# Delta layer of a two-layer model: head of the next pair moved to earlier slots, work dealt from VectorE and ScalarE to GpSimd, and M's transpose made by transposing instead of by a third Gram product

## The chip, the cores and the metric

The program runs on one core of one Trainium2 chip. The time is the device time of one launch in microseconds (us), and smaller is better. The profile is of one execution; its stretches are given in us from the start of the span.

## What is computed

The reference is a model of two layers on 16 sequences of 256 tokens of 128 values, all in float32. Layer 0 (a Mamba block with a Fourier branch, and a mixture of experts) is untouched. Layer 1 adds to its input an attention-like part with a delta rule, and a feed-forward part whose operands are rounded to FP4:

```python
q = silu(_depthwise_causal_conv(x @ Wq, conv_q))
k = silu(_depthwise_causal_conv(x @ Wk, conv_k))
v = silu(_depthwise_causal_conv(x @ Wv, conv_v))
beta = jax.nn.sigmoid(x @ Wb)
q, k, v = (_l2norm(hs(q)), _l2norm(hs(k)), hs(v))   # 4 heads of 32
# delta rule, per token:
kS = jnp.einsum('bhk,bhkv->bhv', k_t, S)
delta = (v_t - kS) * b_t[..., None]
S = S + jnp.einsum('bhk,bhv->bhkv', k_t, delta)
o_t = jnp.einsum('bhk,bhkv->bhv', q_t, S)
# then RMS norm, @ Wo, + x, layer norm * ln_g + ln_b
gate = fp4_linear(x, w_gate); y = fp4_linear(x, w_up)
return fp4_linear(jax.nn.silu(gate) * y, w_down)
```

## The kernel before

The change is inside `layer1` (line 1342 on), which takes 890 us at the end of the program. It has no scheduler: each engine has its own program, written as functions of a slot number, and the order is a table, `AT`, with `CONV`, `XQ` and `HQ` beside it.

The work is done in 8 **turns**, one for each pair of sequences. A turn `i` has 16 **slots**. Each engine runs, in every slot, `main(i)` (the delta rule of pair i), `tail(i - 1)` (norm, output projection, layer norm of the pair before), `feed(i)` (the FP4 feed-forward of pair i) and `head(i + 1)` (projections, convolution, norms and transposes of the pair after). Slots 0 to 7 are chunk 0 (the first 128 tokens of both sequences, s = 0 and 1), slots 8 to 15 chunk 1.

`main`, slot 0 of a chunk: TensorE makes Gram products of 128x512 for the two sequences: M in `bank[A]`, the transpose of M in `bank[C]` (both L1468 and L1469, with block-diagonal keys `bd` as the moving operand), and the masked query product PT (L1476). ScalarE copies M out; VectorE starts X and its transpose XT from M and from `bank[C]` (`grow`, L1793) and masks PT (L1807). Slots 1 to 6 are six **levels** that invert a triangular matrix by doubling: XT·M into `bank[A]` and a transpose of XT (L1491), ScalarE copies QT and X (L1639), QT·X, and VectorE grows XT from the result (L1793; L1816 in the last). Each level waits for the one before. Slot 7: D from XT (ScalarE copies it), then the output from PT and D, and in chunk 0 the state S, which VectorE masks (L1825) and for which the Gram products of slot 8 wait. ScalarE resets X and XT to the identity with four copies of 128x512.

`head`: projections in slot 7 (three of 128x512, and beta), convolution on VectorE in slots 7, 8 and 9 (L1926, L1928), transposes to tokens in slot 11 (L1588), squares in slot 12, norms and products with beta in slot 13 (L1944 to L1947), transposes to features in slot 14 (L1596). ScalarE copies these out and then builds `bd` with eight copies of 32x384 (`heads(i, 0)`, for chunk 0; `heads(i, 1)`, for chunk 1, follows in slot 1 of the pair's own turn).

`feed`: VectorE rounds x in slots 0 to 3 and h in slots 6 to 13 in 13 pieces (`fp4`, L1868 to L1891), the gate and up products are in slots 5 and 6, the transposes of h in slot 12 (L1562), the down product in slot 13. `tail`: slots 0 to 5, ending on VectorE with three steps of 128x512 (L1855 to L1857) that apply gain and offset and add to `acc`.

VectorE's own steps are chained by a semaphore (`link`). GpSimd does nothing here but three memsets at the start (L1446 to L1448), for which TensorE and ScalarE wait. SyncE loads the input of the next pair once beta is made, and stores a pair once `res_added` has come.

```python
NPAIR, ROW, G = B // 2, 2 * L, 4
NL, H = NLEV - 1, P // 2
SLOTS = 2 * (NL + 2)
```

## Time and profile before

| what | value |
| --- | --- |
| median of 3 runs (2699.68 to 2703.22) | 2703.06 us |
| the profiled execution's own time | 2701.67 us |
| its span | 2699.8 us |
| busy in the span: TensorE, VectorE, ScalarE, GpSimd | 79%, 70%, 47%, 34% |
| layer 1's first turn begins | 1809.3 us |
| mean of the six middle turns (1911.16 to 2576.83) | 110.9 us |

### The profile page before, as it was taken

The page shows a single profiled execution, that of the slowest core. Times are in us where ns is not written, and L with a number is a line of the kernel's source. Part 1 is how long each engine was busy: PE and PEld are TensorE (multiplying, and loading weights), DVE is VectorE, ACT ScalarE, POOL GpSimd, SP SyncE. Part 2 cuts the span into 40 slices and gives each one's busy share as a digit, 9 for nine tenths or more (in the row PEclk, how much of TensorE's full clock was granted, in tenths as well). Part 3 has the DMA queues.
Part 4 walks back from the last instruction along what each step waited for, and adds up shares of the span by engine and source line. Part 5 has one row for each costly group of instructions (what it writes and reads, how often), then busy time and mean ns, then how long its engine had stood idle before and what let it go on. Part 6 is the DMA issues. An engine that isn't in the chain of part 4 may idle for free. (4 is left out here: it accounts for less than half of the span.)

```text
span 2699.8 us, 26905 instructions
## 1 busy us (share of the span) xinstructions
PE 2129.0 (79%) x8777; PEld 1277.6 (47%) x8777; DVE 1889.8 (70%) x1938; ACT 1256.6 (47%) x2186; POOL 907.8 (34%) x549
## 2 busy tenths in 40 slices
PE   3703869989898998989899893049888898888987
PEld 2302724334343433434343341027776777777776
DVE  5610147988889798797988984866567575675755
ACT  1101455556556555655646541434454444444442
POOL 0053025766666665666756563000000000000000
PEclk7856979999898998989999897559889898898987
DMA  7002332324333333333323231510000000000000
GB/s 265 0 22 64 109 118 103 129 90 142 119 109 121 124 105 111 127 111 116 118 102 139 100 121 38 159 47 13 5 17 19 0 19 8 12 19 0 16 13 4
DMA packets 110228, 206.17 MB, mean 76 GB/s; under 512 B 10488, under 2 KB 87475, under 8 KB 93152
## 3 DMA queue, kind: packets, MB, share of 16 engines
q1 hardware_dynamic: 104288, 195.90, 20.6%
q0 software_dynamic: 5888, 9.61, 1.9%
q8 instruction: 29, 0.48, 0.1%
q14 instruction: 23, 0.19, 0.0%
HBM read 181.72 MB, written 27.26 MB: 77 GB/s over the span
## 5 line engine op out<-in xcount | busy, mean ns | idle before, releaser
L400 POOL TENSOR_TENSOR m_h<-m_h,m_crow 128x1024 f32<-128x1024 f32 x256 | 596.3, 2351 | 431.0 <-DVE m_h L707 251.8
L714 DVE TENSOR_TENSOR_SCAN m_h<-m_dA,m_h 128x1024 f32<-128x1024 f32 x256 | 571.8, 2275 | 162.6 <-ACT m_dA L498 159.4
L644 PE MATMUL m_psY<-m_h,mc_ident 128*128 128x512 f32 x768 | 364.5, 612 | 34.3 <-DVE m_h L720 29.9
L498 ACT ACTIVATE m_dA<-m_delta,m_negA 128x510 f32<-128x510 f32 x512 | 325.1, 678 | 107.4 <-DVE m_h L714 106.6
L707 DVE TENSOR_TENSOR m_h<-m_brow,m_dx 128x2048 f32<-128x2048 f32 x128 | 336.6, 2630 | 5.4 <-PE m_psY L644 5.0
L613 PE MATMUL m_psF<-m_G,mc_wf 128*128 128x512 f32 x640 | 300.6, 617 | 16.1 <-ACT m_Z L509 16.1
L1457 PE MATMUL a_bank<-a_XT,a_M 128*128 128x128 f32 (+1 forms) x1536 | 212.3, 287 | 67.5 <-DVE a_XT L1793 67.5
L644 PEld LDWEIGHTS m_psY<-m_h,mc_ident 128*128 128x128 f32 x768 | 147.7, 194 | 226.7 <-issue 181.1
L1457 PEld LDWEIGHTS a_bank<-a_XT,a_M 128*128 128x128 f32 (+1 forms) x1536 | 191.7, 199 | 89.9 <-DVE a_XT L1793 71.4
L613 PEld LDWEIGHTS m_psF<-m_G,mc_wf 128*128 128x128 f32 x640 | 122.4, 196 | 192.8 <-issue 163.4
L1639 ACT ACTIVATE a_QT<-a_bank 128x256 f32<-128x256 f32 x192 | 74.3, 387 | 260.0 <-PE a_bank L1457 258.6
L1457 PE MATMUL a_bank<-a_QT,a_X 128*128 128x128 f32 (+1 forms) x1536 | 177.8, 269 | 0.0
L1793 DVE COPY_PREDICATED a_XT<-lc_levels,a_bank 128x256 f32<-128x256 int32 x192 | 99.0, 543 | 112.5 <-PE a_bank L1457 108.5
L1457 PEld LDWEIGHTS a_bank<-a_QT,a_X 128*128 128x128 f32 (+1 forms) x1536 | 169.6, 185 | 2.7 <-ACT a_QT L1639 2.7
L600 PE MATMUL m_psG<-m_xnp,mc_wk 128*128 128x512 f32 x256 | 130.6, 657 | 23.3 <-ACT m_u L461 13.0
L613 PE MATMUL m_psF<-mc_dft,m_Z 128*128 128x512 f32 x256 | 116.6, 598 | 1.0 <-ACT m_Z L513 1.0
L613 PE MATMUL m_psF<-mc_dft,m_U 128*128 128x512 f32 x256 | 116.4, 598 | 0.0
L600 PE MATMUL m_psG<-m_u,mc_xp 128*64 128x512 f32 (+1 forms) x128 | 74.2, 710 | 52.7 <-ACT m_dt L463 52.0
L1457 PE MATMUL a_bank<-a_bd,a_fm 128*128 128x512 f32 x192 | 105.9, 710 | 7.2 <-ACT a_wdT L1639 3.7
L933 POOL DMA_INDIRECT slots_scratch<-r_xbuf,r_ibuf x64 | 63.1, 986 | 136.0 <-issue 133.2
L1491 PE MATMUL a_bank<-lc_ident,a_XT 128*128 128x128 f32 x640 | 108.3, 296 | 0.0
L1793 DVE COPY_PREDICATED a_X<-lc_levels,a_M 128x256 f32<-128x256 int32 x32 | 23.6, 737 | 116.0 <-ACT a_M L1639 115.7
(315 smaller groups left out, 3287.6 us busy)
## 6 DMA issues: line engine op xcount, KB each, us to landing
m_brow<-bc_scratch SPq DMA_DIRECT2D x64, 1024.0 KB, 4.9
m_crow<-bc_scratch SPq DMA_DIRECT2D x64, 1024.0 KB, 4.7
cr_convw<-in_convw SPq DMA_DIRECT2D x1, 5120.0 KB, 22.9
e_w<-in_w SPq DMA_DIRECT2D x16, 256.0 KB, 2.9
slots_scratch<-r_zeros SPq DMA_DIRECT2D x1, 2560.0 KB, 9.3
e_xs<-slots_scratch SPq DMA_DIRECT2D x8, 320.0 KB, 4.7
rows_scratch<-e_ys POOLq DMA_DIRECT2D x8, 320.0 KB, 4.6
xrows<-in_x SPq DMA_DIRECT2D x4, 512.0 KB, 5.1
```

Source lines behind the costliest of these rows:

```text
L400: pool.tensor_tensor(hs, hs, crow[:, g % 2, 2 * k:2 * k + 2, :], ALU.mult).then_inc(hc_done, 1)
L498: ins = act.activation(dA[:, e % 2, n, :, 1:], dr, ACT.Exp, scale=negA[:, r, k:k + 1])
L600: mm = pe.matmul(out, lhsT=lhsT, rhs=rhs, start=start, stop=stop)
L613: mm = pe.matmul(psF[:], lhsT=lhsT, rhs=rhs, start=n == 0, stop=n == len(mms) - 1)
L644: mm = pe.matmul(psY[:, c, :], lhsT=ident[:], rhs=turned(h[:, un % NB, n, :]), start=False, stop=un >= 14 and n == last - 1)
L707: dve.tensor_tensor(h[:, un % NB], brow[:, g % 2], dx[:, r, c, :].unsqueeze(1).broadcast_to([P, 4, ROW]), ALU.mult).then_inc(dbu_done, 1)
L714: dve.tensor_tensor_scan(hq, dA[:, k].rearrange("p n s l -> p (n s l)"), hq, 0.0, ALU.mult, ALU.add).then_inc(scan_done, 1)
L933: pool.indirect_dma_start(slots_dram, bass.IndirectOffsetOnAxis(ap=ibuf[:, b, k, n:n + 1], axis=0), xbuf[:, b, n, :], None, bounds_check=N ...
L1457: return pe.matmul(out, lhsT=lhsT, rhs=rhs, start=start, stop=stop, **kw)
L1491: ins = pe.transpose(bank[:, C[s], hd * P:(hd + 1) * P], XT[:, s, hd, :], ident[:])
L1639: return act.activation(out, in_, ACT.Copy)
L1793: return dve.copy_predicated(cols_h(T, 1 << k, t), mask.bitcast(I32), source)
```

## The change

The table of slots is new: projections in slot 1, convolution in 2, 5 and 6, transposes to tokens in 9, squares in 10, norms in 11 and 12, transposes to features in 13; gate and up products in 6 and 7, transposes of h in 14, down product in 15; the tail's layer norm one slot later. The pieces of the FP4 rounding are dealt out anew. What follows D in slots 7 and 15 (output, state) is now in a function `close` that comes after `tail`, `feed` and `head` of that slot.

The Gram product of the transpose is gone. After M is copied out, TensorE transposes its four heads into `bank[C]`.

GpSimd has a program of its own: it resets X and XT (from ScalarE), builds `bd` by multiplying rows of features with a mask, 128x1024 four times a pair (from ScalarE), multiplies v by beta (from VectorE), and does the last three steps of the layer norm (from VectorE). The memset of `bd` is gone.

```diff
-    AT = dict(dve_sq=0, act_rms=1, dve_on=1, pe_oT=2, act_oT=2, pe_y=3, dve_res=3, act_std=4, dve_ln=5, pe_xqT=4,
-              act_xqT=4, pe_gu=5, act_gu=5, dve_gu=5, pe_hT=12, act_hT=13, pe_down=13, dve_down=14, pe_proj=7, act_proj=7,
-              act_silu=10, pe_tok=11, act_tok=12, dve_nsq=12, act_norm=13, dve_norm=13, pe_fm=14, act_fm=14, act_bd=1)
-    CONV = (7, 8, 9)
-    XQ, HQ = {0: 3, 1: 3, 2: 6, 3: 2}, {6: 1, 7: 4, 8: 2, 9: 1, 10: 3, 11: 2, 13: 1}
+    AT = dict(dve_sq=0, act_rms=1, dve_on=1, pe_oT=2, act_oT=2, pe_y=3, dve_res=4, act_std=5, dve_ln=6,
+              pe_xqT=4, act_xqT=4, pe_gu=6, act_gu=6, dve_gu=6, pe_hT=14, act_hT=14, pe_down=15, dve_down=15,
+              pe_proj=1, act_proj=1, act_silu=8, pe_tok=9, act_tok=9, dve_nsq=10, act_norm=11, dve_norm=11, pe_fm=13, act_fm=13)
+    CONV = (2, 5, 6)
+    XQ, HQ = {0: 1, 1: 4, 2: 3, 3: 6}, {7: 1, 8: 2, 9: 3, 10: 1, 11: 2, 12: 2, 13: 3}
...
-                pool.memset(QT[:], 0.0)
-                pool.memset(bd[:], 0.0).then_inc(s_["pads_zeroed"], 1)
+                pool.memset(QT[:], 0.0).then_inc(s_["pads_zeroed"], 1)
...
+                def reset(s):
+                    step()
+                    pool.tensor_copy(X[:, s], over_h(ident[:]))
+                    pool.tensor_copy(XT[:, s], over_h(ident[:])).then_inc(s_["x_reset"], 1)
+
+                def heads(i):
+                    wait("tok_out", 4 * i + 4)
+                    wait("beta_out", 2 * i + 1)
+                    hv = tok[:, :, 2, :].rearrange("p n (h d) -> p n h d", d=AD)
+                    pool.tensor_tensor(hv, hv, beta[:, 0].unsqueeze(3).broadcast_to([P, G, AH, AD]), ALU.mult)
+                    own = masks[:, 1, 0::AD].unsqueeze(1).unsqueeze(3).broadcast_to([P, 2, AH, P])
+                    for ck in range(2):
+                        for s in range(2):
+                            wait("fm_out", 4 * i + 2 * s + ck + 1)
+                            rows = fm[:, 2 * s + ck, 0:2].unsqueeze(2).broadcast_to([P, 2, AH, P])
+                            ins = pool.tensor_tensor(bd[:, ck, s], rows, own, ALU.mult)
+                        ins.then_inc(s_["bd_out"], 1)
+
+                def norm(i):
+                    wait("ln_ready", i + 1)
+                    v = xres[:]
+                    step(pool.tensor_tensor(v, v, over_n(lng_s[:]), ALU.mult))
+                    step(pool.tensor_tensor(v, v, over_n(lnb_s[:]), ALU.add))
+                    pool.tensor_tensor(acc[:], acc[:], v, ALU.add).then_inc(s_["res_added"], 1)
+
+                def turn(i, has_last, has_next):
+                    if has_last:
+                        norm(i - 1)
+                    release(i, 0)
+                    if has_next:
+                        heads(i + 1)
+                    release(i, 1)
+                    clear()
...
-                            mm(bank[:, A[s], :], fm[:, n, 2, :], flat(bd[:, ck, s, 1]))
-                            mm(bank[:, C[s], :], fm[:, n, 1, :], flat(bd[:, ck, s, 2])).then_inc(s_["gram_ready"], 1)
+                            mm(bank[:, A[s], :], fm[:, n, 2, :], flat(bd[:, ck, s, 1])).then_inc(s_["gram_ready"], 1)
...
+                        for s in range(2):
+                            wait("m_out", at(i, ck, s) + 1)
+                            for hd in range(AH):
+                                ins = pe.transpose(bank[:, C[s], hd * P:(hd + 1) * P], M[:, s, hd, :], ident[:])
+                            ins.then_inc(s_["gram_ready"], 1)
...
+                def close(i, slot):
+                    ck, k = divmod(slot, NL + 2)
+                    if k == NL + 1:
                         wait("pt_out", at(i, ck, 0) + 2)
...
-                        for s in range(2):
-                            reset(s)
...
                             grow(0, 0, X[:, s], cols_h(M[:, s], 1, 0))
+                            wait("gram_ready", at(i, ck, 0) * 3 + 4 + s + 1)
                             grow(1, 0, XT[:, s], cols_h(h4(C[s]), 1, 1)).then_inc(s_["x_ready"], 1)
...
-                            dve.tensor_tensor(hd(3), hd(1), bcast(beta[:, 1, n, :], AD), ALU.mult)
-                            ins = dve.tensor_tensor(hd(2), hd(2), bcast(beta[:, 0, n, :], AD), ALU.mult)
+                            ins = dve.tensor_tensor(hd(3), hd(1), bcast(beta[:, 1, n, :], AD), ALU.mult)
```

`release(i, ck)` waits for D of each sequence and calls `reset`; `step` makes GpSimd wait for its own last instruction.

TensorE at the end of a turn, before the change: the transposes to features (L1596), the products of S and R, the output, and behind the branch the Gram products of the next turn.

```order
L1596 MATMUL a_bank<-lc_ident,a_tok 128x128 x12
L1457 MATMUL a_bank<-a_S,a_late 128x128 x2
...
L1457 MATMUL a_bank<-a_R,a_XT 128x32 x4
L1457 MATMUL a_bank<-a_S,a_late 128x128
L1457 MATMUL a_bank<-a_D,a_PT 128x32 x4
L1457 MATMUL a_bank<-a_S,a_late 128x128
L1457 MATMUL a_bank<-a_D,a_PT 128x32 x4
L1625 REGISTER_ALU
L1625 COMPARE_AND_BRANCH
L1457 MATMUL a_bank<-a_bd,a_fm 128x512 x6
L1457 MATMUL a_bank<-a_XT,a_M 128x128 x8
```

The same place now: the transposes of h come first (L1643; those to features are two slots up), and the down product (`a_wdT`) stands between R's products and the output.

```order
L1643 MATMUL a_bank<-lc_ident,a_a 96x128
L1522 MATMUL a_bank<-a_S,a_late 128x128 x2
...
L1522 MATMUL a_bank<-a_R,a_XT 128x32 x4
L1522 MATMUL a_bank<-a_wdT,a_hqT 128x128 x6
...
L1522 MATMUL a_bank<-a_S,a_late 128x128
L1522 MATMUL a_bank<-a_D,a_PT 128x32 x4
...
L1706 COMPARE_AND_BRANCH
L1522 MATMUL a_bank<-a_bd,a_fm 128x512 x4
L1544 MATMUL a_bank<-lc_ident,a_M 128x128 x8
```

Nothing of the head is left between the last level and the next turn, and the Gram products are four with eight transposes of M behind them.

VectorE in slots 6 and 7 now: two steps of h, a convolution, the other two steps of h, the first piece of the rounding of h (L1934 to L1937), and only then S (L1894), before the levels of chunk 1 (L1859).

```order
L1972 TENSOR_TENSOR a_h<-a_g,a_bank 128x352
...
L1992 TENSOR_SCALAR a_qkv<-a_pad,lc_cw 128x512
L1994 SCALAR_TENSOR_TENSOR a_qkv<-a_pad,lc_cw,a_qkv 128x512 x3
...
L1972 TENSOR_TENSOR a_h<-a_g,a_bank 128x352
L1934 TENSOR_REDUCE a_scale<-a_h 128x88
L1935 TENSOR_SCALAR a_scale<-a_scale 128x88
L1936 RECIPROCAL a_rscale<-a_scale 128x88
L1937 TENSOR_SCALAR a_scale<-a_scale 128x88
...
L1894 TENSOR_TENSOR a_S<-a_bank,lc_masks 128x128
```

On TensorE there is now nothing between the output of chunk 0 and the Gram products that wait for S, where the projections stood.

GpSimd in a middle turn, which had no instruction there before:

```order
L1492 TENSOR_TENSOR a_xres<-a_xres,lc_lng 128x512
L1493 TENSOR_TENSOR a_xres<-a_xres,lc_lnb 128x512
L1494 TENSOR_TENSOR a_acc<-a_acc,a_xres 128x512
...
L1473 COPY a_X<-lc_ident 128x512
L1474 COPY a_XT<-lc_ident 128x512
...
L1480 TENSOR_TENSOR a_tok<-a_tok,a_beta 128x4x128
...
L1486 TENSOR_TENSOR a_bd<-a_fm,lc_masks 128x1024
```

The resets of chunk 1 (four copies) stand behind the four products for `bd` on this engine.

## Rows read from the trace of the kernel before

**Rows 1.** Windows by stage: us, busy of PE, PEld, DVE, ACT, POOL, PEclk, DMA
```profile
2243.09:2354.96 111.87, 97.24 (x670) 83.20 (x671) 73.59 (x123) 52.19 (x122) 0.00 (x0) 0.90 0.04 12
2354.96:2464.97 110.01, 96.21 (x671) 82.75 (x671) 73.85 (x123) 52.20 (x122) 0.00 (x0) 0.90 0.04 12
```
**Rows 2.** Waits, the six middle turns: in total us, times, longest
```profile
PE a_bank L1457 <- DVE a_XT L1793: 52.7, 21, 4.9
PE a_bank L1457 <- ACT a_D L1639: 19.5, 7, 2.8
PE a_bank L1596 <- DVE a_acc L1917: 9.2, 6, 1.5
```
**Rows 3.** Timeline of PE, one turn: start, us, what, [idle before it]
```profile
2247.78 8.23 PE L1457 MATMUL a_bank<-a_bd,a_fm 128*128 128x512 f32 x12 [0.37 <-ACT a_o L1639]
...
2262.80 1.26 PE L1457 MATMUL a_bank<-a_XT,a_M 128*128 128x128 f32 x8 [3.22 <-DVE a_XT L1793]
...
2276.11 1.06 PE L1457 MATMUL a_bank<-a_XT,a_M 128*128 128x128 f32 x8
2277.00 0.60 PE L1491 MATMUL a_bank<-lc_ident,a_XT 128*128 128x128 f32 x4
2277.44 1.95 PE L1457 MATMUL a_bank<-a_QT,a_X 128*128 128x128 f32 x16
...
2297.13 2.74 PE L1457 MATMUL a_bank<-a_xT,lc_wqkv 128*128 128x512 f32 x6
...
2300.52 5.40 PE L1457 MATMUL a_bank<-a_bd,a_fm 128*128 128x512 f32 x12
...
2315.60 2.07 PE L1457 MATMUL a_bank<-a_XT,a_M 128*128 128x128 f32 x8 [4.89 <-DVE a_XT L1793]
```
**Rows 4.** Timeline of DVE, then ACT, the same turn
```profile
2286.22 0.69 DVE L1855 TENSOR_TENSOR a_xres<-a_xres,lc_lng 128x512 f32<-128x512 f32 x1
...
2294.45 1.62 DVE L1868 TENSOR_REDUCE a_scale<-a_h 128x88 f32<-128x1408 f32 x1
...
2297.41 0.49 DVE L1825 TENSOR_TENSOR a_S<-a_bank,lc_masks 128x128 f32<-128x128 f32 x2
...
2308.67 3.27 DVE L1882 SCALAR_TENSOR_TENSOR a_lo<-a_a,a_lo 128x1408 f32<-128x1408 f32 x2
...
2350.27 4.24 ACT L1639 ACTIVATE a_bd<-a_fm 32x384 f32<-32x384 f32 x8
```
**Rows 5.** A window behind the idle 4.89 us; columns as in rows 1
```profile
2315.50:2318.00 2.50, 2.40 (x11) 2.40 (x12) 2.37 (x4) 0.29 (x1) 0.00 (x0) 0.50 0.00 0
```
**Rows 6.** Timeline of PE and DVE in the last turn, at the products of slot 8
```profile
2631.29 0.56 DVE L1825 TENSOR_TENSOR a_S<-a_bank,lc_masks 128x128 f32<-128x128 f32 x2
...
2632.00 7.08 PE L1457 MATMUL a_bank<-a_bd,a_fm 128*128 128x512 f32 x12 [0.74 <-DVE a_S L1825]
```
**Rows 7.** Groups of POOL by line and form, whole span: count, busy, mean ns
```profile
L400 POOL TENSOR_TENSOR m_h<-m_h,m_crow 128x1024 f32<-128x1024 f32 x256 | 596.3, 2351 | 431.0 <-DVE m_h L707 251.8 <-DVE m_h L720 178.8
L384 POOL TENSOR_TENSOR m_xtok<-m_xtok,m_outs 128x512 f32<-128x512 f32 x8 | 10.2, 1281 | 22.7 <-ACT m_outs L455 22.5
L1448 POOL MEMSET a_bd<- 128x6144 f32 x1 | 5.2, 5223 | 0.0
L1447 POOL MEMSET a_QT<- 128x1024 f32 x1 | 1.0, 957 | 0.0
```
**Rows 8.** By line: count, duration in ns, least, median, most
```profile
L416 POOL TENSOR_TENSOR m_chosen<-m_chosen,gate x32: 616/2662/2744, 401.0 to 1638.4; 128x256 f32<-128x256 f32 x32
L707 DVE TENSOR_TENSOR m_h<-m_brow,m_dx x128: 2264/2510/4750, 369.9 to 1629.0; 128x2048 f32<-128x2048 f32 x128
L714 DVE TENSOR_TENSOR_SCAN m_h<-m_dA,m_h x256: 2255/2270/2292, 372.6 to 1635.9; 128x1024 f32<-128x1024 f32 x128
```
**Rows 9.** Timeline at the start of the layer
```profile
1764.36 5.16 DVE L1869 TENSOR_SCALAR a_scale<-a_scale 128x48 f32<-128x48 f32 x1
...
1769.58 5.46 PE L1457 MATMUL a_bank<-a_xT,lc_wqkv 128*128 128x512 f32 x6 [11.94 <-POOL a_bd L1448]
```

More of the change, by code:

```diff
@@ L1451, in _ @@
+                wait("consts_loaded", 16 * consts.LOADS)
+                for s in range(2):
+                    reset(s)
+                heads(0)
+                clear()
+                turn(0, False, True)
+                with pool.Fori(1, NPAIR - 1) as i:
+                    turn(i, True, True)
+                turn(NPAIR - 1, True, False)
+                norm(NPAIR - 1)
             @block.tensor
@@ L1472, in main @@
                         else:
-                            wait("proj_out", i * 3 + 6) if not last else wait("hT_out", i * 4)
+                            wait("h_out", i * G + G)
                         for s in range(2):
@@ L1526, in main, with tail @@
                                 mm(bank[:, C[s], P:2 * P], tok[:, n, 1, :], D[:, s, :]).then_inc(s_["s_ready"], 1)
-                def tail(i, slot):
+                def tail(i, slot, has_next=False):
                     if slot == AT["pe_oT"]:
                         wait("on_ready", i + 1)
+                        if has_next:
+                            wait("proj_out", 3 * i + 9)
                         for n in range(G):
@@ L1556, in feed @@
                         wait("hq_ready", i + 1)
-                        if not last:
-                            wait("tok_out", (i + 1) * 4 + 4)
+                        if has_next:
+                            wait("fm_out", (i + 1) * 4 + 4)
                         wait("pt_out", at(i, 1, 0) + 2)
@@ L1591, in head @@
                         wait("keys_ready", i + 1)
-                        if not alone:
-                            wait("down_out", i)
+                        wait("tok_out", i * 4 + 4)
                         for n in range(G):
@@ L1959, in turn @@
                             head(i + 1, slot)
+                        close(i, slot)
                     clear()
```

99 lines of the change are left out of this document (57 added, 42 removed).

## The prediction

> **What bounds the kernel now.** I read the windows by stage first, then the waits of TensorE, then the timeline of one turn, engine by engine. The change touches only the last 936 us, where TensorE is busy for 97 us of a turn of 111 us and VectorE for 74 [rows 1]. So a turn is TensorE's work, plus its idle time, plus what it loses at half clock. The reader should see these three apart:
>
> - Idle. In six turns TensorE waits 52.7 us for a grown XT, 8.8 a turn: 3.22 us at the second level of chunk 0 and 4.89 at that of chunk 1 [rows 2, 3]. There VectorE has masks, squares, rounding or convolution ahead of the grow (one such row is 3.27 us [rows 4]). At the end of a turn it waits 2.77 us for D, which ScalarE copies only behind the eight copies for `bd` (4.24 [rows 4]), and 1.53 us for VectorE ahead of the transposes to features [rows 2]; with two small waits (0.23 for R, 0.37 for o [rows 3]) that is 4.9 us.
> - Clock. PEclk is 0.90 over a turn [rows 1]. It is 0.50 behind the 4.89 us of idle [rows 5], and the six Gram products (12 records) take 8.23 us in slot 0 against 5.40 in slot 8 [rows 3]. Read in windows of 1 us, 20.7 us of a turn are at 1.2 GHz, of which 3.1 are idle: 17.6 / 2 = 8.8 us lost.
> - Work: 96.7 busy less 8.8 is 87.9 us at 2.4 GHz.
>
> **The change, part by part** (us per middle turn; a level costs TensorE 4.45: twice 0.89 + 0.44, and 1.78 [rows 3]).
>
> *Gram and transposes.* Four products of 0.90 (5.40 / 6 [rows 3]) go, 3.6. Sixteen transposes come, in groups of four at 0.44 (start to start [rows 3]): 1.8. M's copy is done under PT's products, but XT now grows after the last transposes, 0.7 us a chunk that nothing covers: 1.4. Net **-0.4**.
>
> *Levels.* I walk VectorE's list against TensorE's. The projections (3.4, start to start [rows 3]) now stand in slot 1, so in chunk 0 the second level starts at 7.0 us after the first, while VectorE, behind PT, squares and one piece of rounding (5.5) and a grow (0.6), has XT at 6.1: the 3.22 is gone. The rest of chunk 0 leaves 0.4, with 5.0 of VectorE's work in slot 2 against 4.45 + 0.44 on TensorE. In chunk 1 slot 8 holds two pieces of rounding, and XT comes at 5.8 against 5.1: 0.7. Slots 10 to 12 load VectorE with 4.3, 5.15 and 4.8 besides a grow of 0.8 each, against 4.45: they leave 0.85, 0.7 and 1.55, and the transposes to features then wait 0.75 for the norms. Sum 4.95 against 8.8: **-3.8**. VectorE's relief, above all the three steps of 0.69 [rows 4], is in these lists already.
>
> *End of the turn.* D's copy is now covered by the down product (2.6) and no `bd` copy is ahead of it. 4.9 goes. Late next: the transposes of h wait for the last piece of rounding, 1.65, since a `bd` product on GpSimd (2.35 [rows 7]) holds it up; R costs 0.6, o 0.4. **-2.25**.
>
> *S.* This is the new wait. In slot 7 TensorE has 2.3 us of output and state left behind the gate products, and then the Gram products wait for S; the projections that hid this are gone. VectorE has the last two steps of h, then the first piece (2.84, from 1.62 [rows 4] and three small ones), then S (0.49). In the last turn, without projections, TensorE waited 0.74 there [rows 6], with D's products (1.7) besides behind the gate products; these now stand ahead of them: 0.74 + 1.7 = 2.45. To that comes GpSimd. Its three steps of the layer norm (1.28 each [rows 7]) and its resets fall on the convolution of slot 6. A GpSimd product of 128x256 took 0.62 us at the least and 2.66 in the median, and VectorE's L707 2.26 at the least and 4.75 at the most [rows 8], so each waits the other out; a tiny tensor_scalar took 5.16 us beside a memset [rows 9]. Alternating one by one, the convolution and the small steps end 3.3 us later. **+5.75**. The Trainium skill, "SBUF — State Buffer", section "Who interferes with whom", says that a VectorE instruction with two SBUF inputs contends with a GpSimd instruction that reads SBUF. By that the convolution's steps all wait, as I take it. The trace does not agree throughout: the scan, with two inputs, runs beside L400 and took 2.255 to 2.292 us in all 256 cases [rows 8]. If the convolution's form is like the scan, this term is about 2.7; that is a rival below.
>
> *Clock.* The long idle stretches go, but 5.75 us at S stay, and the last turn shows 7.08 for 5.40 behind only 0.74 of idle [rows 6]. I take 1.7 at slot 8, the same as there, and 3.0 at the end of the turn, where transposes and 128x32 products stand together: 4.7 against 8.8. Bounds: none, and 8.8. **-4.1**.
>
> *Unknown costs.* No row shows GpSimd's copy of the identity. Bounds are half the memset of 128x1024, 0.48, and the product of 128x512, 1.28 [rows 7]; I take 0.8, as it reads one operand. `bd`: 2.35 by the row of the same size, at most 4.7 with a VectorE instruction before each. It is ready 7 us ahead of the Gram product; the resets queued behind it end some 2.6 us ahead of X's first grow. Free with that cover; without it, each us falls on the turn. What ScalarE loses (two times 4.24 [rows 4] and the resets) is worth only what stands above. SyncE's order is unchanged; it stores a pair about 7 us later and loads the next operands well ahead of their slots.
>
> Sum: -0.4 - 3.8 - 2.25 + 5.75 - 4.1 = **-4.8 us** a turn, six turns: -29. First turn, without tail: -3.5. The start: without the memset (5.22 [rows 7]) all begins 5.2 sooner [rows 9], of which the `bd` products and the weights' transposes behind them take some back: -3.5. Last turn and end: the Gram term gives what GpSimd's norm (3 x 1.28 [rows 7] for 3 x 0.69 [rows 4]) takes: 0. Total -36: 2701.7 - 36 = 2666, in the terms of the runs' median, 1.4 above that execution, 2667.
>
> **The rivals.**
>
> *Lighter port.* The convolution and rounding steps pass GpSimd as the scan does. Then 3.3 at S, 1.3 at h and about 0.9 elsewhere go: 5.5 x 7 = 38, so 2629; with no half clock left besides (4.7 x 6), 2601. For it: the scan's rows. Against: L707's.
>
> *The clock stays low.* The four dense products that brought the clock back are partly gone. If it comes back only with the dense products that follow, half of 0.9 + 3.57 us more is lost in each chunk, 2.2 x 2 x 7 = 31: 2698, no change. For it: both chunks begin behind idle time. Against: twelve transposes at a time run at full clock between matmuls. The Trainium skill, "TensorE: Matmul & The Clock Gate", "Part 4: PE-mode transpose", says that a transpose doesn't count as TensorE being busy in the same way; by that rule this rival would hold.
>
> *GpSimd becomes the bound* (the slower side). Its chain behind the transposes to features is four `bd` products and two copies, 4 x 2.35 + 2 x 0.8 = 11.0, and X's first grow waits for the copies. It decides once that chain is 2.6 us longer, and the turn is slower than before from 7.4 longer (1.7 times). At twice the rows, 4.7 each, it costs 11.0 - 2.6 = 8.4 a turn, 7 turns 59: 2667 + 59 = 2726. For it: L416's median of 2.66 for a quarter of the elements. Against: VectorE's work at that place is little.
>
> **How the numbers follow.** Forecast 2667, 0.48; lighter port 0.25; clock 0.13; GpSimd 0.14. The forecast's own bounds: 2640 with the port wait halved, 2694 with all of the clock loss kept. Range 2612 to 2702: it leaves out the slower case and the lightest part of the light one. About 0.2% (5.4 us) is what a measurement can tell from no change. Faster 0.79 (forecast, light port, half of the clock case), same 0.07, slower 0.14.
>
> **What would show it.** The page: TensorE's Gram group with 64 records fewer, GpSimd busy 170 us more, VectorE's busy time up though it has less to do. Turns of some 106 us. Waits: XT 5 us a turn, D near none, and a wait of TensorE for S of some 5 us, which before only the last turn had. First products at 1764 us. Wrong if the wait for S is under 3 us (lighter port), if PEclk in a turn is not above 0.90 (clock), or if X's grow waits for GpSimd's copies.

## The result, and the profile after

The changed kernel takes 2612.5 us (median of 4 runs, 2601.1 to 2619.0), beside 2701.4 us before (4 runs, 2696.0 to 2703.2): ratio 0.967, 95% interval 0.963 to 0.971. The forecast was 2667, and 2612 to 2702 its range: the sign is right, the gain is 89 us where 36 were forecast, and the time stands half a us inside the range, at its fast end. The profiled execution of after took 2611.0 us, its span 2609.3.

The page's line of busy times:

```profile
PE 2066.4 (79%) x8841; PEld 1229.2 (47%) x8841; DVE 1894.4 (73%) x1882; ACT 1157.1 (44%) x1989; POOL 1069.0 (41%) x680
```

Windows, as in [rows 1]: one middle turn from Gram product to Gram product, then the first turn and the last one with the end (us, busy PE, PEld, DVE, ACT, POOL, PEclk, DMA share, GB/s):

```profile
2202.70:2301.76 99.06, 89.80 (x678) 77.10 (x678) 74.36 (x116) 40.17 (x97) 20.95 (x16) 0.97 0.05 13
1804.38:1904.90 100.52, 91.41 (x666) 76.94 (x667) 66.31 (x101) 37.86 (x93) 16.96 (x13) 0.94 0.03 9
2499.97:2609.30 109.33, 85.27 (x652) 74.55 (x652) 65.23 (x107) 31.65 (x81) 12.09 (x14) 0.90 0.04 10
```

VectorE is as busy in a turn as it was [rows 1]; only the turn is shorter, and the granted clock is 0.97 where it was 0.90. The six middle turns together, before and then after:

```profile
1911.16:2576.83 665.67, 580.41 (x4021) 497.92 (x4021) 442.43 (x738) 313.19 (x727) 0.00 (x0) 0.90 0.04 12
1904.90:2499.97 595.07, 539.34 (x4068) 463.10 (x4069) 446.07 (x696) 241.10 (x582) 125.69 (x96) 0.97 0.05 13
```

So TensorE is idle for 14.2 us of a turn before and 9.3 after. With the granted clock read in windows of 1 us, half clock costs 9.5 us of a turn before and 2.7 after. What is left, its work at full clock, is 87.2 us in both. All of the gain in a turn is idle time (4.9) and clock (6.8).

TensorE's waits in the six middle turns, which answer to [rows 2]:

```profile
PE a_bank L1522 <- DVE a_XT L1859: 25.2, 42, 1.6
PE a_bank L1522 <- DVE a_S L1894: 21.5, 6, 3.6
PE a_bank L1677 <- DVE a_tok L2013: 2.7, 6, 0.5
PE a_bank L1522 <- ACT a_o L1719: 2.2, 6, 0.4
PE a_bank L1643 <- DVE a_a L1957: 1.9, 6, 0.3
PE a_bank L1522 <- DVE a_R L1886: 1.4, 6, 0.2
```

The waits for XT fell from 52.7 to 25.2 us, those for D are gone, and a wait for S of 3.58 us is new. TensorE's timeline around that wait and at the end of the turn (start, us):

```profile
2246.57 0.47 PE L1522 MATMUL a_bank<-a_D,a_tok 128*128 128x128 f32 x2
2246.87 0.98 PE L1522 MATMUL a_bank<-a_D,a_PT 128*128 128x32 f32 x8
2247.68 0.47 PE L1522 MATMUL a_bank<-a_D,a_tok 128*128 128x128 f32 x2
2251.73 6.25 PE L1522 MATMUL a_bank<-a_bd,a_fm 128*128 128x512 f32 x8 [3.58 <-DVE a_S L1894]
...
2294.51 1.97 PE L1522 MATMUL a_bank<-a_R,a_XT 128*128 128x32 f32 x16 [0.23 <-DVE a_R L1886]
2296.32 2.92 PE L1522 MATMUL a_bank<-a_wdT,a_hqT 128*128 128x128 f32 x24
2299.08 0.39 PE L1522 MATMUL a_bank<-a_S,a_late 128*128 128x128 f32 x2
2299.30 0.98 PE L1522 MATMUL a_bank<-a_D,a_PT 128*128 128x32 f32 x8
```

The Gram products of slot 8 take 6.25 us, those of slot 0 3.70 (2202.70). Half clock stands only in and behind the wait for S, and the end of the turn runs at full clock.

**Where the 89 us are.** Earlier stages are untouched, but end at another time in every profile (GpSimd's first clear of the layer stands between 1748 and 1765 us in the seventeen profiles). So I measure the layer from that clear. Within a profile, turns without a difference in clock repeat to 0.2 us (93.37 to 93.58 us in the run s_first below); each kernel has one profile, so a turn's time is read from that one.

| us | clear to first Gram product | first turn | a middle turn | last turn and end | layer |
|---|---|---|---|---|---|
| before | 46.0 | 106.6 | 110.98 | 118.0 | 936.5 |
| after | 48.4 | 100.5 | 99.18 | 109.3 | 853.3 |
| difference | +2.4 | -6.1 | -11.80 (x6: -70.8) | -8.7 | -83.2 |
| forecast | -3.5 | -3.5 | -4.8 (x6: -29) | 0 | -36 |

The 6 us up to 89 lie in the earlier stages, which the change doesn't touch; I take them for their spread. The times of whole runs below carry that spread too, so small differences are read from the turns.

### The profile page after: what moved, and what is told of

The parts are those of the page before. It is cut to its first block and busy times, and to the rows that moved or that the text cites. A ratio compares the mean times of both kernels' runs of the same rounds, so it can differ in the third digit from the quotient of the medians.

```text
span 2609.3 us, 27093 instructions
## 1 busy us (share of the span) xinstructions
PE 2066.4 (79%) x8841; PEld 1229.2 (47%) x8841; DVE 1894.4 (73%) x1882; ACT 1157.1 (44%) x1989; POOL 1069.0 (41%) x680
## 5 line engine op out<-in xcount | busy, mean ns | idle before, releaser
L1522 PE MATMUL a_bank<-a_XT,a_M 128*128 128x128 f32 (+1 forms) x1536 | 198.2, 272 | 35.2 <-DVE a_XT L1859 34.5
L1522 PEld LDWEIGHTS a_bank<-a_XT,a_M 128*128 128x128 f32 (+1 forms) x1536 | 172.5, 182 | 54.8 <-DVE a_XT L1859 50.7
L1859 DVE COPY_PREDICATED a_XT<-lc_levels,a_bank 128x256 f32<-128x256 int32 x192 | 96.7, 537 | 78.6 <-PE a_bank L1544 41.7
L1486 POOL TENSOR_TENSOR a_bd<-a_fm,lc_masks 128x1024 f32<-128x1024 f32 x32 | 76.3, 2411 | 158.2 <-ACT a_fm L1719 158.2
L1492 POOL TENSOR_TENSOR a_xres<-a_xres,lc_lng 128x512 f32<-128x512 f32 x8 | 10.2, 1269 | 292.1 <-DVE a_xres L1923 292.1
L1522 PE MATMUL a_bank<-a_bd,a_fm 128*128 128x512 f32 x128 | 82.2, 802 | 31.1 <-DVE a_S L1894 26.9
```

The costliest lines, as they stand in the source:

```text
L1486: ins = pool.tensor_tensor(bd[:, ck, s], rows, own, ALU.mult)
L1522: return pe.matmul(out, lhsT=lhsT, rhs=rhs, start=start, stop=stop, **kw)
L1859: return dve.copy_predicated(cols_h(T, 1 << k, t), mask.bitcast(I32), source)
```

## The experiments

My theory, after this reading: the order of the slots (head, down product, close) carries the gain by taking idle time and half clock from TensorE; the wait for S is VectorE's queue. The rivals: that the work dealt to GpSimd carries it, or the transposes in place of the third product. Below, "a turn" is the mean of the six middle turns of the run's profile, on the scale on which before is 110.98 and after 99.18.

**s_first**: VectorE masks S before it rounds. The pieces of h leave `feed` and become `round_h`, which in slot 7 runs behind `close`.

```diff
                         feed(i, slot)
+                        if slot != min(HQ):
+                            round_h(i, slot)
                         if has_next:
                             head(i + 1, slot)
                         close(i, slot)
+                        if slot == min(HQ):
+                            round_h(i, slot)
```

> Edit: at the boundary of the chunks VectorE masks S before it takes the first piece of rounding h; all else as in the changed kernel. Mine (the queue on VectorE, 2.8 us from the reduction of h to the last small step, is what TensorE waits for at S, 3.58 us, and the half clock of the Gram products behind it, 6.25 us for 3.70, follows from that idle time): the wait at S falls to about 0.8 us, the Gram products of slot 8 pass at full clock, a middle turn goes from 99.2 to about 94, the time to 2572 to 2582 us. Rival (the piece that is now late delays the later pieces, and the waits move to the levels of chunk 1 and to the transposes of h): 96.5 to 98.5 a turn, 2590 to 2608 us. Rival on the clock (the fall to half clock at slot 8 comes of the kind of work before it, not of the wait): the wait goes, 6.25 us stay, about 96.3 a turn, 2590 us.

Measured: 2574.4 us, ratio 0.955 (0.952 to 0.958), a turn 93.41. One turn of TensorE:

```profile
2233.19 3.67 PE L1522 MATMUL a_bank<-a_bd,a_fm 128*128 128x512 f32 x8 [0.47 <-DVE a_S L1894]
```

The wait of 3.58 is 0.47, and the Gram products take 3.67: both parts went, 3.1 idle and 2.55 of half clock, 5.7 of the 5.77 gained. No other wait grew, and the granted clock is 1.00 in all six turns. So the fall at slot 8 came with the wait.

**norm_dve**: the three steps of the layer norm back on VectorE.

```diff
-                        dve.tensor_tensor(v, v, bcast(st[:, 3, :], DM), ALU.mult).then_inc(s_["ln_ready"], 1)
+                        link(dve.tensor_tensor(v, v, bcast(st[:, 3, :], DM), ALU.mult))
+                        link(dve.tensor_tensor(v, v, over_n(lng_s[:]), ALU.mult))
+                        link(dve.tensor_tensor(v, v, over_n(lnb_s[:]), ALU.add))
+                        dve.tensor_tensor(acc[:], acc[:], v, ALU.add).then_inc(s_["res_added"], 1)
```

> Edit: the last three steps of the layer norm are done by VectorE again, as before the change; GpSimd keeps v times beta, the resets and the copies for bd. In the trace of after three convolution steps beside GpSimd's norm take 3.67 us, alone 2.33. Mine (contention costs that stretch some 1.6 us, the three steps cost VectorE 2.1, and the last pieces of h wait for g anyway): convolution back at about 2.33 + 0.49, the wait at S 3.0 to 3.6 us instead of 3.58, time within 0.3% of after, 2604 to 2616 us. The prediction's term (contention at S is worth 3.3 us a turn): the wait at S under 2.5 us, 2600 us or less. Rival (GpSimd's relief of VectorE is what carries the gain): 2.1 us a turn more, 2628 us.

Measured: 2601.1 us, ratio 0.969 (0.965 to 0.972), a turn 99.05, the wait for S 3.43. My expectation held for the turn and the wait (the median time is 3 us under its lower end). GpSimd's norm spares VectorE 2.1 us and gives nothing here. VectorE in the profile of after, and then in that of norm_dve:

```profile
2242.74 0.71 DVE L1992 TENSOR_SCALAR a_qkv<-a_pad,lc_cw 128x512 f32<-128x512 f32 x1
2243.49 3.67 DVE L1994 SCALAR_TENSOR_TENSOR a_qkv<-a_pad,lc_cw,a_qkv 128x512 f32<-128x512 f32 x3
```

```profile
2234.95 0.77 DVE L1985 TENSOR_SCALAR a_qkv<-a_pad,lc_cw 128x512 f32<-128x512 f32 x1
2235.76 2.78 DVE L1987 SCALAR_TENSOR_TENSOR a_qkv<-a_pad,lc_cw,a_qkv 128x512 f32<-128x512 f32 x3
```

Three such steps alone take 2.33 (2223.17 in after), so beside the norm they pay 1.34, beside the copies alone 0.45.

**norm_later**: GpSimd's norm moved behind its resets, off the convolution.

```diff
-                    if has_last:
-                        norm(i - 1)
                     release(i, 0)
+                    if has_last:
+                        norm(i - 1)
```

> Edit, on the changed kernel: GpSimd resets X and XT of chunk 0 first and does the last three steps of the layer norm after them, so that they no longer stand beside VectorE's convolution of slot 6 (3.67 us for three steps, alone 2.33). It measures what contention costs at S. Mine (0.9 of the 3.58 us are contention, the rest VectorE's own queue): convolution back at 2.33 to 2.8, the wait for S 2.4 to 3.2 us, turn 98 to 98.8 against 99.1. The prediction's term (contention costs 3.3 us at S): the wait under 1 us. Rival (the last steps of h wait for the gate products anyway, contention costs nothing there, or it moves onto the reduction of h): the wait stays at 3.4 to 3.6 us.

Measured: 2611.9 us (2 runs), ratio 0.970 (0.966 to 0.975), a turn 99.30, the wait 4.14, longer than expected by any theory. VectorE ahead of S:

```profile
2237.78 3.00 DVE L1994 SCALAR_TENSOR_TENSOR a_qkv<-a_pad,lc_cw,a_qkv 128x512 f32<-128x512 f32 x3
2240.70 0.94 DVE L1972 TENSOR_TENSOR a_h<-a_g,a_bank 128x352 f32<-128x352 f32 x2
2241.76 1.62 DVE L1934 TENSOR_REDUCE a_scale<-a_h 128x88 f32<-128x1408 f32 x1
2243.41 1.25 DVE L1935 TENSOR_SCALAR a_scale<-a_scale 128x88 f32<-128x88 f32 x1
```

GpSimd's last step of the norm, beside that tensor_scalar:

```profile
2243.34 1.26 POOL L1494 TENSOR_TENSOR a_acc<-a_acc,a_xres 128x512 f32<-128x512 f32 x1
```

The reduction beside GpSimd's products costs what it costs alone (1.62). The tensor_scalar of 88 elements starts just behind this step and ends just behind it: 1.25 for 0.21. In after the convolution loses 1.57, but ScalarE's g is ready only at 2246.42 and h starts at 2247.08, so 0.66 of it reaches S. Here h comes 0.48 sooner behind the last gate product, and the tensor_scalar takes 1.04 more: the 0.56 by which the wait grew. The Trainium skill, "SBUF — State Buffer", section "Who interferes with whom", says that tensor_reduce never contends on this chip, that tensor_scalar can, and that the later one is blocked for the whole instruction; this trace agrees, with these rows.

**third_gram**: the third Gram product back, no transposes of M.

```diff
+                            mm(bank[:, C[s], :], fm[:, n, 1, :], flat(bd[:, ck, s, 2])).then_inc(s_["gram_ready"], 1)
-                            for hd in range(AH):
-                                ins = pe.transpose(bank[:, C[s], hd * P:(hd + 1) * P], M[:, s, hd, :], ident[:])
```

> Edit: M's transpose comes from a third Gram product again (bd has three rows, its product on GpSimd is 128x1536), no transposes of M. Mine: TensorE's work rises by 1.8 us a turn and two waits for XT behind the transposes of M (0.50 each) go, so +0.8 a turn, 2612 to 2622 us, if GpSimd's larger bd (3.6 us for 2.2 to 2.4) still stands in cover; where it does not, the reset of X comes late and X's first grow waits: up to 2640 us. Rival (the transposes carry the part of the gain that the prediction missed, 6 to 7 us a turn): 2660 us or more. Rival (the third product, dense, brings the clock back sooner and is worth its time): 2605 us or less.

Measured: 2616.7 us, ratio 0.972 (0.968 to 0.976), a turn 99.24, against 99.18. Undoing the transposes costs nothing a profile can tell in a turn, where I expected 0.8. The product costs 0.9 us for each of the two sequences of a chunk, and the transposes of h now wait 1.18 us instead of 0.32, behind the larger product on GpSimd. Against that stand the transposes, the waits of 0.50 behind them, and a loss of clock behind S that is 0.4 us smaller.

**pool_undone**: GpSimd has no part in a turn. ScalarE makes the eight copies for bd of chunk 1 in slot 5, those of the next pair behind D in slot 15, and the resets behind o.

```diff
+                        if slot == 5:
+                            heads(i, 1)
+                        if slot == SLOTS - 1 and has_next:
+                            heads(i + 1, 0)
+                        for s in range(2):
+                            reset(s)
```

> Edit: GpSimd has no part in a turn: ScalarE copies bd and resets X and XT as before (bd of chunk 1 in slot 5, bd of the next pair's chunk 0 in slot 15, behind D's copies), VectorE multiplies v by beta and does the layer norm, and bd is cleared at the start. The order of the slots and the transposes of M stay as in the changed kernel. Mine (the new order of the slots carries the gain): the start gives its 5 us back, VectorE's 3 us a turn and ScalarE's 11 us are mostly in cover, 1 to 2.5 us a turn: 2622 to 2636 us. Rival (work dealt to GpSimd carries it): most of the 89 us come back, 2665 us or more.

Measured: 2604.2 us, ratio 0.969 (0.965 to 0.973), a turn 99.13. It came out better than I expected, since effects cancel. TensorE's waits in its six middle turns:

```profile
PE a_bank L1456 <- DVE a_XT L1814: 27.1, 36, 2.0
PE a_bank L1456 <- DVE a_S L1849: 16.1, 6, 2.7
PE a_bank L1456 <- ACT a_X L1653: 8.6, 6, 1.4
PE a_bank L1611 <- DVE a_tok L1972: 5.2, 6, 0.9
```

Without contention the wait for S is 2.69 and the Gram products 5.37 instead of 6.25; but ScalarE's copies for bd give a new wait of 1.44 for X, and VectorE's multiplication of v puts 0.4 on the norms.

**table_only**: the edits of pool_undone and third_gram together; what is left of the change is the order, ScalarE's copies for bd in their new slots included.

```diff
-        bd = sb("bd", [P, 2, 2, 2, AH, P])
+        bd = sb("bd", [P, 2, 2, 3, AH, P])
...
+                            ins = copy(bd[rows, ck, s, :, hd, :], fm[rows, 2 * s + ck, 0:3, :])
```

> Edit: both other parts of the change undone at once (GpSimd out of the turn as in the run pool_undone, and the third Gram product back as in third_gram); what is left of the change is the order of the slots and the later close. Mine (the order alone carries the gain; the two runs above left the turn at 98.95 and 99.1 us against 99.1): 98.8 to 99.8 us a turn, ratio to before 0.966 to 0.973. Rival (each of the two stands in for the other, so that undoing one costs nothing and undoing both does): 102 us a turn or more, ratio above 0.98.

Measured: 2621.4 us, ratio 0.973 (0.969 to 0.977); a turn 100.81, single ones 99.1 to 102.2: a us above my range, under the rival's. Of 11.8 us a turn the order alone gives 10.2. The turns differ because a wait of 2.29 for X (the larger bd on ScalarE) was followed by half clock in some and not in others. GpSimd and transposes together are worth 1.6.

**s_undone and s_third**: what they are worth once S is early: s_first with both undone, and with the third product alone.

> Edit: S masked ahead of the first piece of rounding (as in s_first, 93.4 us a turn), with GpSimd out of the turn and the third Gram product back. Mine (VectorE has slack where GpSimd relieved it, TensorE pays 1.8 us for the four products less two waits of 0.50): 93.4 to 95 us a turn, ratio to before 0.954 to 0.962. Rival (once S no longer hides it, GpSimd's share of the work is worth its 2 to 3 us of VectorE's time): 96 us a turn or more.

> Edit, on s_first (93.4 us a turn): M's transpose by a third Gram product, bd of three rows; GpSimd keeps its work. With s_undone (94.9 to 98.3 us a turn) it splits what the transposes and what GpSimd are worth once the wait for S is gone. Mine: TensorE's work +1.8, two waits of 0.50 less, the transposes of h wait 0.9 longer behind the larger product on GpSimd: 94.5 to 95.5 us a turn. Rival (all that s_undone lost is GpSimd's): 93.3 to 93.8. Rival on the clock (dips in the middle of dense work, as s_undone shows them in some turns, come with the third product): single turns of 97 us or more.

Measured: s_undone 2592.3 us, ratio 0.963 (0.959 to 0.966), a turn 96.50, single ones 95.4 to 98.3: the rival holds. s_third 2572.5 us, ratio 0.957 (0.953 to 0.961), 93.79 in every turn: less than I expected, between mine and the rival. So having transposes instead of the product is worth 0.4 us a turn (93.79 against 93.41), and GpSimd 2.7 (96.50 against 93.79). That the wait for S hid this in the changed kernel is my reading.

The 0.4 is not TensorE's. In s_third the transposes of h wait longer than the 0.32 of s_first, behind a GpSimd product of three rows:

```profile
2355.88 1.53 PE L1639 MATMUL a_bank<-lc_ident,a_a 128*128 128x128 f32 x12 [1.18 <-DVE a_a L1952]
```

That is 0.86, more than the whole difference. Without it s_third would be 0.5 us a turn faster than s_first. Transposing pays here because it makes GpSimd's product smaller.

**close7**: chunk 0's products of D, and S, ahead of the second half of the gate products, as before.

```diff
                         main(i, slot)
+                        if slot == NL + 1:
+                            close(i, slot)
...
-                        close(i, slot)
+                        if slot != NL + 1:
+                            close(i, slot)
```

> Edit: in the changed kernel the products of D at the end of chunk 0 (output and state) and S come ahead of the second half of the gate products again, as before the change; the end of chunk 1 stays as changed. Mine (the wait for S is a matter of what VectorE has ahead of it): the wait of 3.58 us for S goes to under 0.5, the Gram products pass at full clock unless a new wait comes in: the gate products are now last, and the two Gram products that reuse their banks wait for h, 1 to 2 us. Turn 94.5 to 96.5 us, against 99.1. Rival on the clock (it is the 128x32 products and transposes ahead that bring it down, not idle time): with these now followed by 4.5 us of gate products the clock is full even with a wait of 2 us. Rival (the D products waited for a covered copy of D, which is now bare): 1.2 us there in addition.

Measured: 2580.9 us, ratio 0.958 (0.955 to 0.962), turns of 93.5 or 95.2, mean 94.65. The wait for S is gone, none of the new waits came but 1.33 for XT. In the turns of 95.2 the clock is halved over 4 us with no wait ahead:

```profile
2311.00:2312.00 1.00, 1.00 (x11) 1.00 (x10) 1.00 (x1) 0.28 (x1) 1.00 (x2) 0.95 0.00 0
2312.00:2313.00 1.00, 1.00 (x6) 1.00 (x6) 0.96 (x2) 0.02 (x1) 1.00 (x2) 0.50 0.42 120
```

That is so in four of the six middle turns; in the other two the same instructions run at full clock. What stands ahead are 8 products of 128x32 of tok with XT (16 records) and 4 to 8 of D with PT, in a row. In after, half of the gate products stand between the two kinds, and the clock never falls there. The rival on the clock looked for full clock behind a wait and can't be judged, but there is a fall without idle time. The kernel before, which has the same row of small products there, shows it in some turns too. These projections follow it at once, and took 2.74 us a turn earlier [rows 3]:

```profile
2407.88 4.04 PE L1457 MATMUL a_bank<-a_xT,lc_wqkv 128*128 128x512 f32 x6
```

That led to the last experiments.

**end_undone**: on pool_undone, at the end of the turn bd ahead of D and the products of D ahead of the down product, as before the change.

```diff
+                        if slot == SLOTS - 1 and has_next:
+                            heads(i + 1, 0)
                         main(i, slot)
+                        if slot == SLOTS - 1:
+                            close(i, slot)
```

> Edit, on the run pool_undone (98.95 us a turn): at the end of chunk 1 ScalarE copies bd of the next pair ahead of D, and the products of D come ahead of the down product, as both were before the change. Mine (the idle time at the end of a turn and the half clock behind it, which before cost 4.9 and 3 to 4 us, are this arrangement): TensorE waits 2 to 3.5 us for D, the Gram products of slot 0 take 5.2 to 6.5 us instead of 3.70, the turn 103 to 105 us. Rival on the clock (what was before the change a slow Gram came from somewhere else, as the longer waits of the levels): the wait comes, the Gram products stay at 3.70, 101 to 102 us. Rival (the down product in any place covers D): under 100 us.

Measured: 2654.6 us, ratio 0.985 (0.981 to 0.989), a turn 105.78, 6.65 more than pool_undone and 0.8 above my range. TensorE:

```profile
2326.02 0.77 PE L1456 MATMUL a_bank<-a_S,a_late 128*128 128x128 f32 x2 [1.94 <-ACT a_D L1656]
2326.59 1.75 PE L1456 MATMUL a_bank<-a_D,a_PT 128*128 128x32 f32 x8
2328.15 0.78 PE L1456 MATMUL a_bank<-a_S,a_late 128*128 128x128 f32 x2
2328.72 1.75 PE L1456 MATMUL a_bank<-a_D,a_PT 128*128 128x32 f32 x8
2330.28 5.39 PE L1456 MATMUL a_bank<-a_wdT,a_hqT 128*128 128x128 f32 x24
2335.51 3.60 PE L1456 MATMUL a_bank<-a_bd,a_fm 128*128 128x512 f32 x8
```

The wait is 1.94. Half clock does not reach the Gram products (3.60, I had expected 5.2 or more) but lies over everything between: 1.75 for 0.98, 5.39 for 2.92.

**end_close**: the same without the wait: bd copied behind D, the products of D still ahead of the down product.

> Edit, on the run pool_undone (98.95 us a turn): the products of D at the end of chunk 1 come ahead of the down product, as in end_undone, but ScalarE copies bd behind D. Mine (the half clock in end_undone, from the wait of 1.94 us for D over 9 us, follows the idle time, not the order of the products): D is waited for 0 to 0.4 us, TensorE stays at full clock to the end of the turn, 98.5 to 99.7 us a turn, against 105.8 for end_undone. Rival (small products standing together bring the clock down without a wait, as close7 and s_sq_act show in single turns): half clock over some 3 to 9 us in all or some turns, 100.5 to 104 us.

Measured: 2621.5 us (2 runs), ratio 0.973 (0.968 to 0.978), a turn 102.24. The rival holds, my expectation does not:

```profile
2291.40 1.97 PE L1456 MATMUL a_bank<-a_R,a_XT 128*128 128x32 f32 x16 [0.23 <-DVE a_R L1847]
2293.21 0.47 PE L1456 MATMUL a_bank<-a_S,a_late 128*128 128x128 f32 x2
2293.51 0.98 PE L1456 MATMUL a_bank<-a_D,a_PT 128*128 128x32 f32 x8
2294.32 0.52 PE L1456 MATMUL a_bank<-a_S,a_late 128*128 128x128 f32 x2
2294.64 1.76 PE L1456 MATMUL a_bank<-a_D,a_PT 128*128 128x32 f32 x8
2296.21 5.42 PE L1456 MATMUL a_bank<-a_wdT,a_hqT 128*128 128x128 f32 x24
```

No wait but 0.23 for R, and the clock halves with the second set of products of D. The same instructions with the down product between the two kinds of 128x32 products, in pool_undone and in after, run at full clock. So of the 6.65 us that end_undone lost, 3.1 come with the order of the products alone, and 3.5 with the wait for D. Not all of it stands at the turn's end: in both runs the Gram products of slot 8 also take some 6.2 us in most turns, where pool_undone has 5.37 in five of six, behind the same wait of 2.69. The expectation names s_sq_act as a fall without a wait; its falls stand behind a wait of 2.16, as the next experiment shows.

**s_sq_act and s_sq_pool**: on s_first, the squares for the norms of q and k (1.23 us of VectorE in slot 10) on ScalarE, or on GpSimd.

```diff
-                        link(dve.tensor_tensor(sq[:], qk, qk, ALU.mult))
+                        act.activation(sq[:], tok[:, :, 0:2, :], ACT.Square).then_inc(s_["norm_sq"], 1)
```

> Edit, on s_first: the squares for the norms of q and k (1.23 us of VectorE in slot 10, 128x1024) are made by ScalarE's Square in a gap of 3.1 us that it has there. In chunk 1 TensorE waits for VectorE's grow 0.56, 0.42 and 1.61 us and 0.45 for the norms. Mine (VectorE's list bounds this stretch one for one): 1.0 to 1.3 us a turn less, 92.1 to 92.4, ratio to before 0.945 to 0.952. Rival (Square needs a load of ScalarE's function table, 1.28 us as with Sqrt, and QT and X wait behind it): 93 us or more.

> Edit, on s_first: the same squares by GpSimd, ahead of v times beta. VectorE has two rounding pieces beside it (1.62 us each alone, 3.22 beside the bd product). Mine (what VectorE is spared, 1.23, it pays in contention, GpSimd's 128x1024 product at 2.2 to 3.3 us beside a tensor_scalar and a scalar_tensor_tensor): 93.2 to 94.2 us a turn, no gain, where ScalarE's variant gains 1.2. Rival (contention is light as in the scans of the earlier stage): 92.1 to 92.5, as with ScalarE.

Measured: s_sq_act 2576.4 us, ratio 0.956 (0.953 to 0.959), turns of 93.25 and 94.5. That is no gain over s_first: 93.90 in the mean against 93.41. Square took 1.04 us and no table load, so the rival's time came, but not its reason. The wait of 0.42 went, that of 1.61 became 2.16: VectorE stood idle for the 1.23 it was spared. In three of the six turns the clock falls behind this 2.16, in three it doesn't. Behind it in one turn of each kind (columns as in [rows 1]):

```profile
2264.00:2265.00 1.00, 1.00 (x11) 1.00 (x10) 0.97 (x2) 0.55 (x2) 0.00 (x0) 1.00 0.00 0
2358.00:2359.00 1.00, 1.00 (x7) 1.00 (x6) 1.00 (x1) 0.07 (x1) 0.00 (x0) 0.50 0.00 0
```

s_sq_pool: 2594.0 us, ratio 0.965 (0.961 to 0.969), turns of 96.0 to 97.7, worse than I expected:

```profile
2244.76 2.41 POOL L1480 TENSOR_TENSOR a_sq<-a_tok 128x1024 f32<-128x1024 f32 x1 [11.76 <-ACT a_tok L1721]
...
2245.45 2.46 DVE L1947 TENSOR_SCALAR a_hi<-a_a 128x1408 f32<-128x1408 f32 x1
2247.95 2.35 DVE L1950 SCALAR_TENSOR_TENSOR a_lo<-a_a,a_lo 128x1408 f32<-128x1408 f32 x1
```

The two pieces beside it cost 0.8 and 0.7 more, one slot earlier, and TensorE waits 2.13 us there for 0.56.

**s_sq_act_hq and s_third_sq_hq**: the spared time used: a piece of rounding moves from slot 11 to slot 10.

```diff
-    XQ, HQ = {0: 1, 1: 4, 2: 3, 3: 6}, {7: 1, 8: 2, 9: 3, 10: 1, 11: 2, 12: 2, 13: 3}
+    XQ, HQ = {0: 1, 1: 4, 2: 3, 3: 6}, {7: 1, 8: 2, 9: 3, 10: 2, 11: 1, 12: 2, 13: 3}
```

> Edit, on s_sq_act (93.25 us a turn without a dip of the clock): one piece of rounding moves from slot 11 to slot 10, where the squares left VectorE 2.24 us of idle time. Mine (VectorE's work counts slot by slot: the 1.23 us saved in slot 10 were idle there, since the next grow waits for TensorE, and the wait stood behind slot 11's list): the wait of 2.16 us goes to about 0.5, a turn 91.5 to 92 us, ratio to before 0.942 to 0.948. Rival (something else ends that wait, as the norms behind ScalarE's root): 93 us or more.

> Edit: the same two edits on s_third (93.75 us in every turn, without a dip). Mine: 91.9 to 92.5 us a turn, even from turn to turn. Rival (the dips of the clock come with shorter idle time, whatever makes M's transpose): turns that differ by 1 to 2 us.

Measured: 2565.4 us, ratio 0.952 (0.949 to 0.955), a turn 92.52; and 2565.6 us, ratio 0.953 (0.949 to 0.957), 92.89. Both turns are 0.4 to 0.5 us above my ranges, and the first is under its rival's 93. The wait of 2.16 is gone, its place takes one of 0.83, and the transposes to features wait 0.80 for the norms where they waited 0.45. Turns are even again, with the clock at 1.00. So VectorE's work counts by the slot, not in sum. Both are faster than the changed kernel by some 1.5% of the time before, 40 to 50 us; the first is the version to keep (in its layer 801 us against 853).

## Why the prediction was right in sign and 53 us short

Two terms failed most. The forecast gave contention 3.3 us of the wait for S, and it cost 0.7 to 0.9. And it kept 3.0 us of half clock at the end of the turn, where none came, because the moved down product stands between the small products. For a middle turn the forecast was 106.2 and 99.2 came. In sums: idle time was to rise by 1.1 us and fell by 4.9; half clock was to give 4.1 and gave 6.8; TensorE's work was to fall by 1.8 and stayed. The forecast also counted 8.8 us of half clock before, where windows of 1 us over the six turns give 9.5.

By its own steps (idle terms 14.75 forecast against 9.16, the sum of the twelve waits in the timeline):

- *Gram and transposes, -0.4*: the number came (s_third less s_first is 0.4), but by luck. It holds the 0.86 of the larger GpSimd product, which this term did not have; without that TensorE loses 0.5 by the transposes. XT waits 0.50 a chunk where I took 0.7, but the work I let fall by 1.8 fell by 0.7 (523.3 us busy in six turns of s_first, 527.8 in s_third, both at full clock). Where the 0.7 went in the whole change, from before to after, isn't shown.
- *Levels, -3.8, 4.95 left*: with the 1.4 above 6.35 us were to remain, 4.66 do. Place by place I took 0.4 in chunk 0's later slots (0.33), and in chunk 1 0.7, 0.85, 0.7 and 1.55 (0.29, 0.56, 0.42, 1.61), and 0.75 for the norms (0.45). Walking the two engines' lists slot by slot worked here; it found the largest one to 0.06. s_sq_act_hq shows why: each slot has a budget of its own.
- *End of the turn, -2.25, 2.65 left*: mis-sized, 0.92 came (0.32, 0.23, 0.37). The product for bd does hold up the last piece of rounding (3.22 us for 1.62, at 2289.03) and the wait came, but at 0.32; which step of my walk was too long stays open.
- *S, +5.75*: the wait came where it was forecast, at 3.58. The queue (2.45 forecast) is right: pool_undone, with only VectorE's queue, waits 2.69. The 3.3 for contention is what failed: 0.9 by pool_undone, 0.7 by what of the convolution's loss reaches h in after. The convolution does contend (3.67 for 2.33), but I let each of seven GpSimd steps cost a step of VectorE, and ignored that h waits for the gate products meanwhile.
- *Clock, -4.1, 4.7 left*: the other step that failed. At slot 8 I took 1.7 and 2.55 came. At the end of the turn I kept 3.0 "where transposes and 128x32 products stand together", and nothing came. The mechanism was right: end_close, with the old order, loses 3.1 with no wait there. But the change moves the down product between them. I had used that product to cover D's copy, and forgot that it also separates the small products.
- *First turn, -3.5*: -6.1, of which idle time gives 4.1 and half clock 1.7. *Last turn, 0*: -8.7. I counted the Gram term against GpSimd's norm and left the clock at nothing without a reason. Half clock cost 12.3 us there before and 3.3 after, and idle time grew by 0.8. It had fallen on the turn's first Gram products, from the end of the turn ahead (8.44 us before, 3.67 after, 1.8 of it the third product), and on its own end (the products of D 1.75 before, 0.98 after).
- *The start, -3.5*: +2.4, the wrong sign. The memset is gone and the projections start 3.4 us sooner behind the clear (the forecast had 5.2; they now wait for the load of their input), but the rounding of the weights stands beside GpSimd's four products for bd. VectorE, in after:

```profile
1791.58 4.41 DVE L1951 SCALAR_TENSOR_TENSOR a_hi<-a_a,a_hi 128x352 f32<-128x352 f32 x2
1796.02 2.12 DVE L1953 SCALAR_TENSOR_TENSOR a_lo<-a_hi,a_lo 128x352 f32<-128x352 f32 x1
1800.32 0.53 DVE L1957 TENSOR_TENSOR a_a<-a_lo,a_scale 128x352 f32<-128x352 f32 x1
```

A step that takes 0.53 alone (the same one in pool_undone, at 1788.43) takes 2.12, and the transposes of the weights wait 8 us. With GpSimd out (pool_undone) the start takes 43.9.

The rivals: contention is not light in kind (the steps double), and the wait for S was not under 3 us, so the lighter port was wrong as a mechanism. In size it was nearer than the forecast: 0.9 us at S and at most 0.3 for h, where the forecast had 3.3 and 1.3, and its time (2629) was nearer too. The forecast's bound of 2640 is off too: half of 5.5 us in seven turns is 19, which gives 2648. The clock did not stay low: s_first, with its sixteen more transposes a turn, runs at a granted clock of 1.00 in all its middle turns. GpSimd did not become the bound: its four products took 9.69 us and its resets ended at 2300.0, 3.7 us ahead of X's first grow (2303.70).

What stays open: the order was undone only at the turn's end and at S; the sooner head was never undone alone. Its part is argued from the waits and not shown: the order's 10.2 less the 6.65 of the turn's end leaves 3.5 us of a turn, and in that the loss at S is already paid (in pool_undone 2.69 of wait and 1.7 of half clock). The trace's one hint is the last turn, which has no projections in slot 1 and waits 2.00 us for XT there, where the middle turns wait none. Why the clock falls in some turns and not in others with the same instructions and waits (close7, s_sq_act) stays open too.

## What to carry to other kernels

When a product is moved to cover a copy, look at its other effect: what it separates. A dense product between groups of small ones kept TensorE's clock, worth nearly as much (3.1 us a turn) as the wait it hid (3.5). Balance VectorE against TensorE slot by slot: work taken from a slot that waits for TensorE gives nothing until a later slot's work moves into it. Put a result that the next products wait for ahead of long elementwise work, the cheapest edit here and, at 1.2% of the time, the one that gave most.

## What the runs showed of the hardware

- Half clock came without idle time, behind 128x32 products in a row: in end_close with no wait but 0.23 us ahead of them, and it lasted 7 us over products of 128x128 that ran at full clock in pool_undone; in close7 and before in some turns only.
- The length of a wait alone does not tell what the clock does. At S, 0.47 us left it full, and 2.45 us or more did not; but before's last turn ran at half clock for 4 us behind 0.74 [rows 6], with small products ahead. Among products of 128x128 a wait of 1.61 left it full in all six turns of after, and one of 2.16 in three turns of six (s_sq_act).
- Beside a GpSimd product VectorE's steps differ by kind: scalar_tensor_tensor and tensor_tensor of SBUF operands took longer (0.53 to 2.12, 1.62 to 3.22), a tensor_scalar of 88 elements went from 0.21 to 1.25, a reduction stayed at 1.62, and the scan of the untouched layer was not slowed [rows 8].
- GpSimd's copy of 128x512 took 0.61 us alone and 1.07 beside VectorE; the forecast had 0.8. ScalarE's Square took 1.04 us for 128x1024 and needed no table load, where the root behind it needs one of 1.28 (s_sq_act).
